# A graph network on one core: the products of rows and weights in the pass over sorted rows, on DVE or on Pool

**Profile.** How to read it: one execution, slowest core, us unless ns; L and a number is a source line. 1 busy time by engine, 2 the same in 40 slices (tenths; PEclk the granted TensorE clock), 3 DMA queues, 4 the chain that set the end, 5 groups by cost and what they waited for, 6 DMA issues and landing times. The chain is left out here.

```text
span 6816.4 us, 37815 instructions
## 1 busy us (share of the span) xinstructions
PE 1257.7 (18%) x7894; PEld 1094.8 (16%) x7894; DVE 4937.9 (72%) x12529; ACT 672.1 (10%) x1929; POOL 4306.0 (63%) x4445
## 2 busy tenths in 40 slices
PE   5200000125545533332000000630000010000000
PEld 4100000124444433322000000520000010000000
DVE  5688888798888869987898887755554554545556
ACT  0122222101111101100000000310000000000001
POOL 0777777647777770015777776347777767777774
PEclk9555555555555555556555555865555555555555
DMA  9556555324444437743666664113333323333332
GB/s 372 194 200 207 201 198 200 116 87 161 154 155 162 153 123 278 282 180 123 215 219 223 216 217 155 27 51 113 112 106 113 111 80 89 107 112 112 108 113 68
DMA packets 338663, 1058.91 MB, mean 155 GB/s; under 512 B 99253, under 2 KB 162849, under 8 KB 331006
## 3 DMA queue, kind: packets, MB, share of 16 engines
q0 software_dynamic: 166752, 401.68, 19.9%
q1 hardware_dynamic: 123362, 375.40, 15.3%
q10 hardware_dynamic: 48316, 279.41, 11.4%
HBM read 628.66 MB, written 427.59 MB: 155 GB/s over the span
## 5 line engine op out<-in xcount | busy, mean ns | idle before, releaser
L628 POOL DMA_INDIRECT rows<-table,idx x3136 | 2993.5, 955 | 1011.4 <-issue 998.1
L1075 DVE SCALAR_TENSOR_TENSOR sums<-sums,cg,psA 128x132 f32<-128x132 f32 (+2 forms) x3462 | 1204.8, 348 | 86.6 <-ACT psA L1016 29.1
L560 POOL DMA_INDIRECT by_src<-ebuf,place x784 | 771.6, 984 | 286.9 <-issue 248.8
L1072 DVE TENSOR_SCALAR sc<-mx 128x4 f32<-128x4 f32 (+1 forms) x224 | 39.5, 176 | 969.3 <-DMA rows<-table,idx 967.5
L824 PE MATMUL psA<-dstf,ones 128*128 128x512 f32 x10 | 9.9, 1113 | 3081.2 <-DVE dstf L1855 3081.2
L1075 DVE SCALAR_TENSOR_TENSOR psA<-psA,cg,dstf 128x128 f32<-128x128 f32 x1566 | 554.3, 354 | 0.9
L824 PEld LDWEIGHTS psA<-dstf,ones 128*128 128x128 f32 x10 | 2.7, 316 | 3082.9 <-DVE sums L1075 2044.7
L1064 DVE TENSOR_TENSOR psA<-rows,psA 128x1848 f32<-128x1848 f32 (+1 forms) x224 | 469.6, 2097 | 5.7
L712 PE MATMUL psA<-attr,sums 128*128 128x49 f32 x1568 | 406.0, 404 | 174.6 <-DVE attr L1221 174.6
L712 PEld LDWEIGHTS psA<-attr,sums 128*128 128x128 f32 x1568 | 397.0, 326 | 180.8 <-DVE attr L1221 180.8
L579 POOL DMA_INDIRECT spread_wide<-rows,nidx x147 | 157.2, 1070 | 311.8 <-DVE rows L1064 217.7
(11 more groups left out here) (290 smaller groups left out, 4809.5 us busy)
## 6 DMA issues: line engine op xcount, KB each, us to landing
dstf<-spread_wide SPq DMA_DIRECT2D x168, 924.0 KB
states<-sums ACTq DMA_DIRECT2D x150, 952.0 KB, 4.0
rows<-by_src SPq DMA_DIRECT2D x55, 1035.0 KB, 5.4
states<-sums ACTq DMA_DIRECT2D x56, 1008.0 KB, 6.0
spread_wide<-sums SPq DMA_DIRECT2D x56, 924.0 KB, 25.1
states<-sums ACTq DMA_DIRECT2D x56, 903.0 KB, 7.2
rows<-table,idx POOLq DMA_INDIRECT x3136
msg<-low_rows SPq DMA_DIRECT2D x28, 896.0 KB, 4.7
```

Of the source, the lines that this page charges most:

```text
L560: pool.indirect_dma_start(by_src[:, :], bass.IndirectOffsetOnAxis(ap=place[:, s, j:j + 1], axis=0), payload[:, s, j, :], None).then_inc(so ...
L628: pool.indirect_dma_start(rows[:, at:at + GW[ph]], None, table[ph][:, :], bass.IndirectOffsetOnAxis(ap=idx[:, s, j:j + 1], axis=0)).then_i ...
L1072: return dve.tensor_scalar(o_, a_, 1.0, None, ALU.mult)
L1075: return dve.scalar_tensor_tensor(o_, a_, s_, b_, op0, op1)
```

**Timings so far.**

| | before |
|---|---|
| median of 3 runs | 6823.12 us |
| the profiled execution | 6818.16 us |
| its span | 6816.4 us |
| DVE busy, all of the span | 4937.9 us (72%) |
| POOL busy, all of the span | 4306.0 us (63%) |
| ACT busy | 672.1 us (10%) |
| PE busy | 1257.7 us (18%) |
| DMA, mean over the span | 155 GB/s |

**Task.**

```python
h_neigh = relu(feat_in @ W1.T + b1).reshape(n, H, DS)
att_self = lrelu(einsum('nhd,hd->nh', h_self, attention[0]))
att_neigh = lrelu(einsum('nhd,hd->nh', h_neigh, attention[1]))
val = att_self[edge_row] + att_neigh[edge_col]
mx = segment_max(val, edge_row, num_segments=n)
val_exp = exp(val - mx[edge_row]) * edge_val[:, None]
denom = clip(segment_sum(val_exp, edge_row, num_segments=n), 1e-10)
msg = val_exp[:, :, None] * h_neigh[edge_col]
agg = segment_sum(msg, edge_row, num_segments=n) / denom[:, :, None]
```

**Patch.** Pool multiplies the rows by their weights, in place in SBUF, and DVE's additions read the products there. The weights move from PSUM to SBUF. The scores, maxima and weights of a turn are made two turns ahead, so chain flags and maxima have 3 buffers; rows have 4 buffers (the fourth is the tile that held the third buffer of sums and some small operands of the start), sums have 2. The rows' buffer is free for the next transfer once the turn's sums are ready. At the end the last maxima are copied to where the code behind the pass reads them. The unchanged `front` and `fronted` count and await DVE's own small steps.

```diff
+        cg3 = sb("cg3", [P, 3, B])
+        mx3 = sb("mx3", [P, 3, 4 * (B + 1)])
+        exs = sb("exs", [P, 2, 4 * (B + 1)])
...
-        srows = [rows[:, k * (B + 1) * ITEM:(k + 1) * (B + 1) * ITEM].rearrange("p (b k) -> p b k", k=ITEM) for k in range(3)]
-        ssums = [sums[:, 0:B * 136], sums[:, B * 136:2 * B * 136], dflat[:, 1792:1792 + B * 136]]
+        slots = [rows[:, k * (B + 1) * ITEM:(k + 1) * (B + 1) * ITEM] for k in range(3)] + [dflat[:, 0:(B + 1) * ITEM]]
+        srows = [t.rearrange("p (b k) -> p b k", k=ITEM) for t in slots]
+        ssums = [sums[:, s * B * 136:(s + 1) * B * 136] for s in range(2)]
...
-        exqs = [psA[:, 2560:2560 + 4 * (B + 1)], psA[:, 3584:3584 + 4 * (B + 1)]]
+        exqs = [exs[:, s, :] for s in range(2)]
...
-                if g >= 3:
-                    sp.wait_ge(sorted_used, g - 2)
+                if g >= 4:
+                    sp.wait_ge(sums_ready, NG + g - 3)
                 lo = g * B - int(g > 0)
-                sp.dma_start(srows[g % 3][:, int(g == 0):B + 1, :].rearrange("p b k -> p (b k)"),
-                             by_chunk[:, lo:(g + 1) * B, :].rearrange("p b k -> p (b k)")).then_inc(sorted_landed[g % 3], 16)
+                sp.dma_start(srows[g % 4][:, int(g == 0):B + 1, :].rearrange("p b k -> p (b k)"),
+                             by_chunk[:, lo:(g + 1) * B, :].rearrange("p b k -> p (b k)")).then_inc(sorted_landed[g % 4], 16)
...
-                    for g in range(3):
+                    for g in range(4):
...
-                        if g + 1 < NG:
-                            sorted_rows(g + 1)
+                        if g + 2 < NG:
+                            sorted_rows(g + 2)
...
+                    for g in range(NG):
+                        pool.wait_ge(weighed, g + 1)
+                        R4 = srows[g % 4][:, 1:B + 1, 0:ROW].rearrange("p b (h d) -> p b h d", h=4)
+                        e3 = exqs[g % 2].rearrange("p (h b) -> p h b", h=4)[:, :, 1:B + 1].rearrange("p h b -> p b h")
+                        pool.tensor_tensor(R4, R4, e3.unsqueeze(3).to_broadcast([P, B, 4, 33]), ALU.mult).then_inc(messages_made, 1)
...
                 exponentials(0)
+                exponentials(1)
...
-                    if g < NG - 1:
-                        exponentials(g + 1)
+                    if g < NG - 2:
+                        exponentials(g + 2)
...
                 def keep_max(g):
 
-                    S3 = ssums[g % 3].rearrange("p (b w) -> p b w", w=W)
-                    if g >= 3:
-                        dve.wait_ge(pass_saved[g % 3], 16 * (g // 3))
-                    front(cp(S3[:, :, F:F + H].rearrange("p b h -> p h b"), hb(mx)[:, :, 1:B + 1]))
+                    S3 = ssums[g % 2].rearrange("p (b w) -> p b w", w=W)
+                    front(cp(S3[:, :, F:F + H].rearrange("p b h -> p h b"), m3(g)[:, :, 1:B + 1]))
 
                 def weigh(g):
 
                     e3x = hb(exqs[g % 2])[:, :, 1:B + 1]
                     dve.wait_ge(weights_ready, NG + g + 1)
-                    front(tt(e3x, e3x, srows[g % 3][:, 1:B + 1, ITEM - 2].unsqueeze(1).to_broadcast([P, H, B]), ALU.mult))
-
-                def messages(g):
-
-                    eq = hb(exqs[g % 2])
-                    Sp = ssums[(g - 1) % 3][:, (B - 1) * W:B * W]
+                    tt(e3x, e3x, srows[g % 4][:, 1:B + 1, ITEM - 2].unsqueeze(1).to_broadcast([P, H, B]), ALU.mult).then_inc(weighed, 1)
+
+                def carry_sums(g):
+
+                    Sp = ssums[1 - g % 2][:, (B - 1) * W:B * W]
+                    dve.wait_ge(weighed, g + 1)
+                    dve.wait_ge(sums_ready, NG + g)
+                    front(tt(fixr[:, 0:F].rearrange("p (h d) -> p h d", h=H), Sp[:, 0:F].rearrange("p (h d) -> p h d", h=H),
+                             hb(exqs[g % 2])[:, :, 0].unsqueeze(2).to_broadcast([P, H, d1]), ALU.mult))
                     fronted()
-                    dve.wait_ge(sums_ready, NG + g)
-                    tt(msgp[:, 0:B * F].rearrange("p (b h d) -> p b h d", b=B, h=H), h4(srows[g % 3][:, 1:B + 1, 0:F], H),
-                       eq[:, :, 1:B + 1].rearrange("p h b -> p b h").unsqueeze(3).to_broadcast([P, B, H, d1]), ALU.mult).then_inc(sorted_used, 1)
-                    front(tt(fixr[:, 0:F].rearrange("p (h d) -> p h d", h=H), Sp[:, 0:F].rearrange("p (h d) -> p h d", h=H),
-                             eq[:, :, 0].unsqueeze(2).to_broadcast([P, H, d1]), ALU.mult))
-                    dve.wait_ge(sorted_used, g + 1)
-                    fronted()
+                    dve.wait_ge(messages_made, g + 1)
+                    if g >= 2:
+                        dve.wait_ge(pass_saved[g % 2], 16 * (g // 2))
 
                 def add_row(g, j):
 
-                    S3 = ssums[g % 3].rearrange("p (b w) -> p b w", w=W)
+                    S3 = ssums[g % 2].rearrange("p (b w) -> p b w", w=W)
                     if j:
                         dve.wait_ge(acc_step, accs.value())
                     prev = S3[:, j - 1, 0:F] if j else fixr[:, 0:F]
-                    m = stt(S3[:, j, 0:F], prev, cg[:, g % 2, j:j + 1], msgp[:, j * F:(j + 1) * F], ALU.mult, ALU.add)
+                    m = stt(S3[:, j, 0:F], prev, cg3[:, g % 3, j:j + 1], srows[g % 4][:, j + 1, 0:F], ALU.mult, ALU.add)
                     if j < B - 1:
                         m.then_inc(acc_step, 1)
                         accs.add()
                     else:
                         m.then_inc(sums_ready, 1)
 
+                def front_of(g):
+
+                    chain_flags(g)
+                    chain_costs(g)
+                    carry_max(g)
+                    scores(g)
+                    max_so_far(g)
+                    max_of_all(g)
+                    below_max(g)
+                    fronted()
+                    weigh(g)
+
                 def edge_bias(g):
 
                     dve.wait_ge(ebias_done, g + 2)
                     tt(e3[:, :, g * B:(g + 1) * B], psX[:, 0:8 * B].rearrange("p (b h) -> p h b", h=8),
                        beb[:, :].unsqueeze(2).to_broadcast([P, 8, B]), ALU.add).then_inc(ebias_kept, 1)
 
-                link(dve.memset(ssums[2][:, (B - 1) * W:B * W], 0.0))
-                link(dve.memset(mx[:, :], 0.0))
+                link(dve.memset(ssums[1][:, (B - 1) * W:B * W], 0.0))
+                link(dve.memset(mx3[:, :, :], 0.0))
                 dve.wait_ge(keys_in, 32)
                 dve.tensor_copy(fixi[:, 2:3], cslast[0]).then_inc(firstsrc_ready, 1)
-                link(ts(tA, ident[:, :], cslast[0], ALU.mult))
-                dve.tensor_scalar(tB, ident[:, :], cslast[1], None, ALU.mult).then_inc(diag1_ready, 1)
-                chain_flags(0)
-                chain_costs(0)
-                carry_max(0)
-                scores(0)
-                max_so_far(0)
-                max_of_all(0)
-                below_max(0)
-                keep_max(0)
+                link(ts(tA1, ident[:, :], cslast[0], ALU.mult))
+                dve.tensor_scalar(tB1, ident[:, :], cslast[1], None, ALU.mult).then_inc(diag1_ready, 1)
+                front_of(0)
+                front_of(1)
                 dve.wait_ge(diag1_done, 1)
                 chain_masks(1, cslast[0], cslast[1])
                 dve.tensor_copy(chunkf[:, 1:2], cslast[0]).then_inc(order_open, 1)
                 dve.wait_ge(order_open, 1)
-                weigh(0)
                 for g in range(NG):
-                    messages(g)
+                    carry_sums(g)
                     add_row(g, 0)
-                    if g < NG - 1:
-                        chain_flags(g + 1)
-                        add_row(g, 1)
-                        chain_costs(g + 1)
+                    keep_max(g)
+                    add_row(g, 1)
+                    if g < NG - 2:
+                        chain_flags(g + 2)
                         add_row(g, 2)
-                        carry_max(g + 1)
+                        chain_costs(g + 2)
                         add_row(g, 3)
-                        scores(g + 1)
+                        carry_max(g + 2)
                         add_row(g, 4)
-                        max_so_far(g + 1)
+                        scores(g + 2)
                         add_row(g, 5)
+                        max_so_far(g + 2)
                         add_row(g, 6)
-                        max_of_all(g + 1)
                         add_row(g, 7)
+                        max_of_all(g + 2)
                         add_row(g, 8)
-                        below_max(g + 1)
                         add_row(g, 9)
-                        keep_max(g + 1)
+                        below_max(g + 2)
                         add_row(g, 10)
+                        edge_bias(g)
                         add_row(g, 11)
-                        edge_bias(g)
                         add_row(g, 12)
-                        weigh(g + 1)
+                        weigh(g + 2)
                         add_row(g, 13)
                     else:
```

(64 more changed lines are left out.)

**After the run.** Change in run time: +0.86%.

| | before | after |
|---|---|---|
| median of 8 runs | 6823.84 us (6821.97 to 6827.19) | 6883.83 us (6875.56 to 6887.57) |
| ratio to before, 95% interval | | 1.0086 [1.0075, 1.0097] |
| span of the profiled execution | 6816.4 us | 6877.1 us |
| one turn of the pass, most of them | 8.07 us | 9.06 us |
| start of the pass's first carry to that of its last, 55 turns | 2558.12 to 3002.10 us | 2564.41 to 3060.07 us |

A forecast was written before the change was run, and what follows sets the result against it. DVE was taken to bound the pass, busy 163.39 of 170 us. Its remaining 6.06 us plus Pool's 4.0 us make 10.1 us a turn, 2.0 us more; 56 turns add 112 us: 6935 us, 8 times in 10 between 6725 and 6990.

The forecast's parts named there:

- The size of Pool's product: Pool's multiplication of 1848 elements in each turn: 2.7 to 5.3 us, taken as 4.0 us.
- DVE's 6.06 us: DVE's turn of 8.06 us without the 2.00 us product that moves to Pool; the rest was to stay.
- The rival, both engines side by side: In the pass, additions and products overlap: 6.3 us a turn, about 98 us less, 6725 us; chance of faster 0.30.
- The transfers were sized by their share of time: Transfers of a turn: 0.76 x 8.06 = 6.1 us of all DMA engines, so 6.3 us a turn was taken.
- the two-input ones: DVE instructions with two SBUF inputs, here the additions, exclude a GpSimd instruction reading SBUF for a whole instruction.

**Why the prediction was right, and where its sizes were off.**

**The direction and the cause.** The forecast was 6935 us, slower, because Pool's product and DVE's instructions would exclude each other now that both read two operands in SBUF; 6883.83 us was measured, against 6823.84 us before. The cause holds. The main cause of the 60 us is that DVE stands still while Pool multiplies: the carry, the multiplication that takes the last sums of a turn on to the next and is the first instruction of DVE's turn, takes 3.28 us in place of 0.28 and ends 0.16 us after Pool's product of 3.41 us. With the product taken away from Pool and nothing put in its place (the rows stay unweighted) the kernel took 6766.11 us, and the same carry, on the same operands, 0.30 us. With the product put back on DVE, which wrote it to PSUM for the additions, and all else as changed, it took 6827.21 us, and the carry 0.29 us. The Trainium skill, "SBUF — State Buffer", section "Who interferes with whom", says that an instruction of DVE with two SBUF inputs contends with one of GpSimd that reads SBUF, not with one that only writes it. The traces agree on both: 3.28 us beside the product, 0.30 us beside a memset of 1.68 us.

**Where in the turn.** The forecast put the product right behind the turn's last addition, in front of the whole next turn. That is nearly where it stands: it starts beside the last addition, 0.29 us ahead of the next carry.

**The size of Pool's product.** It was put at 4.0 us, in the middle of bounds of 2.7 and 5.3 us estimated from Pool's small instructions, and measured 3.41 us. This is the larger part of the miss: 0.6 us a turn, 33 us in 56 turns (56 x 0.59).

**What a turn loses.** The forecast added the whole product to DVE's 6.06 us. But the product begins 0.29 us before the carry, beside the last addition; the held carry ends 0.16 us after the product; and 0.28 us of its length are its own work. So DVE loses 3.41 - 0.29 + 0.16 - 0.28 = 3.0 us, another 0.4 us a turn less than forecast. A turn grows by 3.0 - 2.0 = 1.0 us and not 2.0. Over 55 turns that is 51.7 us, 0.94 us in the mean, as no product holds DVE in the first turn. The ends of the pass were left out of the sum. The first carry begins 6.3 us later, 5.3 us of it because two instructions are held there for 2.85 us, each beside one of the first two products, and the end of the pass is 2.2 us longer. These 8.5 us go the other way and by luck hide a part of the two misses a turn.

**The other side.** The rival, both engines side by side, was priced at 6725 us, with turns of 6.3 us set by the transfers. Where none of DVE's instructions in the usual turns was held, with carry and additions reading PSUM and the small instructions moved behind the product, the kernel (whose sums then leave the products out) took 6780.76 us, and without any product 6766.11 us. The transfers were sized by their share of time, 6.1 us a turn, and without any product they did fill 6.3 us (0.91 of a mean turn of 6.92 us). What the sum left out was when a transfer lands: the change leaves two buffers of sums, and in that run additions waited 26.0 us in 270 us for the save that frees one. A save landed 7.6 us after its issue, against 3.8 us in the kernel before; since the change, the rows' transfer goes out together with it. That the two together make it slow is inferred: neither a third buffer nor an earlier start of the rows' transfer was tried. With no product to exclude anything, and the additions still reading SBUF, the gain was 0.9%, not 1.4%.

**Which instructions are held.** The forecast named only the two-input ones. A copy with one input, from SBUF to SBUF, was held too: 2.44 us in place of 0.21 beside the product, when carry and additions read PSUM. In the turns of the changed kernel this costs nothing, as the carry takes the stop in front of it; at the start of the pass a scaling with one input took 2.85 us in place of 0.23. The Trainium skill says on the page "VectorE: DVE Perf Modes", under mode 2×_2P, that copies and `tensor_scalar` from SBUF to SBUF can use both read ports for one tensor. A hold of one-input instructions fits that, but that these copies ran in this mode is inferred and not shown.

**What to carry to other kernels.**

Before work is moved from DVE to Pool, list where the operands of DVE's instructions lie beside it: here the carry, whose weights had moved from PSUM to SBUF, stood still for 3.0 us beside Pool's product, more than the 2.0 us that had left DVE. Moving one operand back does not help much: with the carry's weights in PSUM the first addition was held in its place, and with the additions' operand there too, a small copy; the turn fell from 9.06 to 8.67 and 8.33 us. Only with the small instructions out of the product's way as well was it 7.09 us in the mean. Such a stop is shown as a long instruction and not as a wait, so compare the lengths of the same instruction in both traces. And when the engine that set the pace is relieved, count the buffers behind it and when their transfers land, not only how busy the transfers are.

**What the runs showed of the hardware.**

- A DVE instruction with both inputs in SBUF that starts behind a Pool product on SBUF ends just after it, 0.16 us with 132 elements: it took 3.28 us (0.30 alone). One of a single element took 3.33 us (0.15 alone). With one input in PSUM the 132 elements took 0.29 us at the same place.
- A DVE instruction with both inputs in SBUF was not held by Pool's memset: 0.30 us beside one of 1.68 us.
- An instruction of DVE with one input and its output in SBUF was held by both kinds of Pool's work: a copy of 56 elements took 2.44 us beside the product and 0.84 us beside a memset, against 0.21 alone; a scaling of 128x128 took 2.85 us beside the product against 0.23.
- Pool's product of 1848 f32 numbers a partition took 3.41 us, DVE's 2.09 us. Its memset of 1904 took 1.68 us.
- Pool's product took 3.37 us beside additions with one input in PSUM and 3.41 us beside a held carry.
- A save of 952 KB from SBUF landed 3.8 us after its issue in the kernel before and 7.6 us where a load of 1035 KB was issued with it (medians).
